# Relation adjacency build of a graph network: both bank copies on ScalarE, one-hots of four pairs in two comparisons

**Profile.** The page is one execution under the profiler, slowest core; times in us unless marked ns, Lnnn a source line. Parts: engine busy times, 40 slices in busy tenths (PEclk is TensorE's granted clock), DMA queues, the critical chain, the costliest instruction groups (busy, mean ns, idle before and its releaser), DMA issues.

```text
span 7382.3 us, 95103 instructions
## 1 busy us (share of the span) xinstructions
PE 5100.1 (69%) x35932; PEld 3189.8 (43%) x35932; DVE 2881.2 (39%) x8139; ACT 1023.3 (14%) x2385; POOL 3605.2 (49%) x3575
## 2 busy tenths in 40 slices
PE   2777699945555555555555346888888868888888
PEld 1455466623333333333333233444444544454444
DVE  5767651145555555555555221111111211111112
ACT  2444430011111111111111000000000000000000
POOL 4000000065556555555555664666666556666665
PEclk6888899956566666666666667999999989999999
DMA  2222225433333333333333333445445444444443
GB/s 73 120 86 86 114 100 226 185 116 101 98 101 98 101 97 98 107 89 109 91 107 93 87 96 129 150 156 173 148 158 160 143 153 137 142 142 141 139 145 103
DMA packets 428468, 904.12 MB, mean 122 GB/s; under 512 B 71170, under 2 KB 335116, under 8 KB 406124
## 3 DMA queue, kind: packets, MB, share of 16 engines
q0 software_dynamic: 169216, 348.44, 17.6%
q1 hardware_dynamic: 129028, 454.04, 16.9%
q10 hardware_dynamic: 129768, 95.53, 4.1%
HBM read 692.22 MB, written 205.05 MB: 122 GB/s over the span
## 4 chain that ended last, share of the span: by engine, by line
PE 44%; DVE 18%; issue 8%; another core or an unknown queue 7%; DVEq 1%; DMA 1%; SPq 0%; ACT 0%; POOL 0%; POOLq 0%
PE bank L1450 22%; PE bank L1408 9%; PE bank L1428 5%; DVE rel_hot L1679 4%; DVE stage L1560 4%; DVE lo_dense_hot L1678 3%; PE bank L1412 2%; PE bank L1495 2%; PE bank L1473 2%; DVE sums L1691 1%; DVE scaled L1730 1%; DVE type_scaled L1730 1%; DVE sums L1737 1%; PE bank L1521 0%
## 5 line engine op out<-in xcount | busy, mean ns | idle before, releaser
L1395 POOL DMA_INDIRECT messages<-table,src_rows x2552 | 2621.1, 1027 | 1773.1 <-PE bank L1412 802.7
L1450 PE MATMUL bank<-slices,pieces 128*128 128x384 fp8e4 x10290 | 1982.9, 337 | 366.4 <-issue 352.3
L1450 PEld LDWEIGHTS bank<-slices,pieces 128*128 128x128 bf16 x10290 | 990.6, 100 | 1206.3 <-issue 701.7
L1428 PE MATMUL bank<-rel_hot,lo_dense_hot 128*128 128x240 bf16 (+1 forms) x2688 | 651.6, 362 | 1093.3 <-DVE stage L1560 1013.5
L1395 POOL DMA_INDIRECT messages<-table,rel_rows x940 | 900.2, 958 | 557.1 <-issue 252.4
L1691 DVE TENSOR_TENSOR sums<-sums,bank 128x120 f32 x873 | 236.6, 271 | 2292.0 <-remote 1841.9
L1408 PE MATMUL bank<-group_hot,messages 128*128 128x120 bf16 x10476 | 911.3, 252 | 251.3 <-issue 132.9
L1408 PEld LDWEIGHTS bank<-group_hot,messages 128*128 128x128 bf16 x10476 | 817.7, 118 | 379.4 <-issue 227.4
L1428 PEld LDWEIGHTS bank<-rel_hot,lo_dense_hot 128*128 128x128 bf16 x2688 | 213.7, 111 | 1449.2 <-DVE stage L1560 1227.9
L1558 ACT CAST stage<-bank 128x500 fp8e4<-128x500 f32 x672 | 387.1, 576 | 2117.6 <-PE bank L1428 1992.0
L1377 POOL IOTA iota_rel_i<- 128x490 int32 x1 | 1.4, 1394 | 1355.0 <-DMA table<-typed_rows 1355.0
(11 more groups left out here) (251 smaller groups left out, 3656.5 us busy)
## 6 DMA issues: line engine op xcount, KB each, us to landing
slices<-relations_d SPq DMA_DIRECT2D x70, 1200.0 KB
slices<-relations_d SPq DMA_DIRECT2D x70, 1152.0 KB
adjacency_d<-adjacency SPq DMA_DIRECT2D x15, 4704.0 KB, 14.5
adjacency<-adjacency_d SPq DMA_DIRECT2D x15, 4704.0 KB, 14.9
relations_d<-stage ACTq DMA_DIRECT2D x84, 500.0 KB
messages<-table,src_rows POOLq DMA_INDIRECT x2552
relations_d<-stage ACTq DMA_DIRECT2D x84, 480.0 KB
inverse<-inverse_d SPq DMA_DIRECT2D x52, 640.0 KB
```

The source lines that it names most:

```text
L1395: pool.indirect_dma_start(messages[:, i % MESSAGES, t, 0:ROWS[v]], None, GATHERED[v], bass.IndirectOffsetOnAxis(ap=rows[:, e:e + 1], axis= ...
L1428: mm = pe.matmul(bank[REL_BANKS[n]][:, q * width:(q + 1) * width], lo_dense_hot[:, b % 2, m + q, :], hot, start=True, stop=True)
L1450: mm = pe.matmul(bank[DENSE_BANKS[K % 2]][:, 0:CHUNK], pieces[M % PIECE_RING][:, tile % PIECE_TILES, piece * P:(piece + 1) * P], slice_of_ ...
```

**Starting point.**

- median of 3 runs: 7379.1 us (7373.52 to 7383.02)
- the profiled execution's own time: 7384.1 us
- its span in the profile: 7382.3 us
- busy TensorE, VectorE, ScalarE, GpSimd: 69%, 39%, 14%, 49%
- first and last build matmul (line 1428): 1533.5 us, 4064.5 us
- TensorE's mean granted clock, 2500 to 3000 us: 0.64 of full speed

**Reference program.**

```python
def rgcn_conv(x, src, dst, etype, W, root, bias):
    seg = dst * R + etype                       # R = 5
    agg = jax.ops.segment_sum(x[src], seg, num_segments=n * R)
    cnt = jax.ops.segment_sum(jnp.ones((src.shape[0],), x.dtype), seg, num_segments=n * R)
    agg = jnp.where(cnt[:, None] > 0, agg / jnp.maximum(cnt, 1.0)[:, None], 0.0)
    return jnp.einsum('nrd,rdk->nk', agg.reshape(n, R, -1), W) + x @ root + bias

edge_index = jnp.stack([src, dst])              # sorted by dst
x = _layernorm(x + sage(x, edge_index))
h = concat([x, node_emb[node_type]])
h = relu(rgcn_conv(h, ..., W1, root1, b1))      # conv 0 of the kernel
h = relu(rgcn_conv(h, ..., W2, root2, b2))      # conv 1
x = _layernorm(x + relu(rgcn_conv(h, ..., W3, root3, b3)))   # conv 2
```

**Change tried.** ScalarE copies both banks of each couple, one after the other, in the half in which the couple is built, and issues the store of a stage right behind its last copy. VectorE no longer copies. The pair one-hots of a tick are made by two comparisons of two tensors (4 x 128 and 4 x 490 elements) instead of eight comparisons of a tensor with a column of scalars. For this each pair's codes are kept twice, as fp16, in the bytes that one fp32 took.

```diff
-        (rel_code, lo_plain), rel_code_end = lay(passed_end, ("rel_code", [P, DENSE_PAIRS], f32), ("lo_plain", [P, DENSE_PAIRS], f32))
+        (rel_code,), rel_code_end = lay(passed_end, ("rel_code", [P, DENSE_PAIRS, 2], f16))
...
-        def evict(engine, n, j):
+        def evict(act, n, j):
...
-            if n == 0:
-                engine.copy(to, from_bank, saturate=False).then_inc(rel_evicted[n], 1)
-            else:
-                engine.tensor_copy(to, from_bank, saturate=False).then_inc(rel_evicted[n], 1)
+            act.copy(to, from_bank, saturate=False).then_inc(rel_evicted[n], 1)
...
                         if 0 <= j < COUPLES:
-                            evict(act, 0, j)
-
-                        if j - 3 >= 0 and (j - 3) % STAGE_COUPLES == STAGE_COUPLES - 1 and j - 3 < COUPLES:
-                            store_stage((j - 3) // STAGE_COUPLES)
+                            for n in range(SLICES):
+                                evict(act, n, j)
+                            if j % STAGE_COUPLES == STAGE_COUPLES - 1:
+                                store_stage(j // STAGE_COUPLES)
...
-                for m in range(BATCH):
-
-                    vec.tensor_scalar(lo_dense_hot[:, b % 2, m, :], iota16[:, :], lo_dense[:, b * BATCH + m:b * BATCH + m + 1], None, ALU.is_equal)
-                    op = vec.tensor_scalar(rel_hot[:, b % 2, m, :], iota_rel[:, :], rel_dense[:, b * BATCH + m:b * BATCH + m + 1], None, ALU.is_equal)
+                pairs = slice(b * BATCH, (b + 1) * BATCH)
+                for hot, codes, iota, cols in ((lo_dense_hot, lo_dense, iota16, P), (rel_hot, rel_dense, iota_rel, REL_COLS)):
+                    op = vec.tensor_tensor(hot[:, b % 2, :, :].rearrange("p u (c t) -> p u c t", t=2),
+                                           iota[:, 0:cols].rearrange("p (c t) -> p c t", t=2).unsqueeze(1).broadcast_to([P, BATCH, cols // 2, 2]),
+                                           codes[:, pairs, :].unsqueeze(2).broadcast_to([P, BATCH, cols // 2, 2]), ALU.is_equal)
                 op.then_inc(rel_hot_made, 1)
...
-                    if v == 0 and 0 <= couple_at(half - 1) < COUPLES:
-                        evict(vec, 1, couple_at(half - 1))
```

More of the change, by code:

```diff
@@ L191, in resnorm_gnn @@
     inverse_of_d = dram("inverse_of_d", (RELATIONS, NODES_PADDED))
-    lo_d = dram("lo_d", (P, DENSE_PAIRS))
-    rel_d = dram("rel_d", (P, DENSE_PAIRS))
+    lo_d = dram("lo_d", (P, 2 * DENSE_PAIRS), f16)
+    rel_d = dram("rel_d", (P, 2 * DENSE_PAIRS), f16)
     relations_d = dram("relations_d", (CHUNKS_DENSE, P, RELATIONS, NODE_TILES * CHUNK // 2), bf16)
@@ L311, in resnorm_gnn @@
             ("stage", [P, 2, RELATIONS * NODE_TILES, STAGE_NODES], f8))
-        (lo_dense,), lo_dense_end = lay(weights_end, ("lo_dense", [P, DENSE_PAIRS], f32))
-        (rel_dense,), rel_dense_end = lay(CODES + NODES_PADDED * 4, ("rel_dense", [P, DENSE_PAIRS], f32))
+        (lo_dense,), lo_dense_end = lay(weights_end, ("lo_dense", [P, DENSE_PAIRS, 2], f16))
+        (rel_dense,), rel_dense_end = lay(CODES + NODES_PADDED * 4, ("rel_dense", [P, DENSE_PAIRS, 2], f16))
         (iota_rel_i,), iota_rel_end = lay(types_end + 2048, ("iota_rel_i", [P, REL_COLS], i32))
@@ L482, in keep_span @@
                     turned_codes = bank[CODE_BANKS[n]][:, 0:width // 2].bitcast(f16)
-                    if n == 0 and s >= FIRST_DENSE_SPAN:
-                        first = max(0, FIRST_DENSE_PAIR - s * SPAN)
-                        act.copy(lo_plain[:, SPAN_PAIRS[s]], turned_codes[:, first:width])
                     act.copy(to[:, cols, :], turned_codes.unsqueeze(2).broadcast_to([P, width, 2])).then_inc(span_kept, 1)
@@ L494, in keep_rel @@
                 turned_codes = bank[CODE_BANKS[0]][:, first // 2:(first + width) // 2].bitcast(f16)
-                act.copy(rel_code[:, cols], turned_codes).then_inc(rel_kept, 1)
+                act.copy(rel_code[:, cols, :], turned_codes.unsqueeze(2).broadcast_to([P, width, 2])).then_inc(rel_kept, 1)
             keep_span(0)
@@ L787, in sage_sync @@
                     sp.wait_ge(span_kept, 3 * SPANS)
-                    sp.dma_start(lo_d, lo_plain[:, :]).then_inc(dense_codes_out, 16)
+                    sp.dma_start(lo_d, lo_code[:, FIRST_DENSE_PAIR:PAIRS, :].rearrange("p n t -> p (n t)")).then_inc(dense_codes_out, 16)
                     sp.wait_ge(rel_kept, SPANS - FIRST_DENSE_SPAN)
-                    sp.dma_start(rel_d, rel_code[:, :]).then_inc(dense_codes_out, 16)
+                    sp.dma_start(rel_d, rel_code[:, :, :].rearrange("p n t -> p (n t)")).then_inc(dense_codes_out, 16)
                 if 2 <= s < CHUNKS + 2:
@@ L1288, in conv_sync @@
                 load_inverse(0, w)
-            sp.dma_start(lo_dense[:, :], lo_d).then_inc(dense_codes_in, 16)
+            sp.dma_start(lo_dense[:, :, :].rearrange("p n t -> p (n t)"), lo_d).then_inc(dense_codes_in, 16)
             for n in range(2):
                 sp.wait_ge(typed_out[n], 16 * len(range(n, CHUNKS, 2)))
-            sp.dma_start(rel_dense[:, :], rel_d).then_inc(dense_codes_in, 16)
+            sp.dma_start(rel_dense[:, :, :].rearrange("p n t -> p (n t)"), rel_d).then_inc(dense_codes_in, 16)
             sp.dma_start(x1_d, x1_T[:, :]).then_inc(x1_spilled, 16)
@@ L1546, in conv_tensor @@
                         dense(v, step)
-        def evict(engine, n, j):
+        def evict(act, n, j):
             u, m = divmod(j, STAGE_COUPLES)
-            engine.wait_ge(rel_psum, j * SLICES + n + 1)
+            act.wait_ge(rel_psum, j * SLICES + n + 1)
             if m == 0 and u >= 2:
-                engine.wait_ge(stage_out[u % 2], 16 * SLICES * (u // 2))
+                act.wait_ge(stage_out[u % 2], 16 * SLICES * (u // 2))
             rows = slice(RELATIONS * SLICE_FIRST[n], RELATIONS * (SLICE_FIRST[n] + SLICE_TILES[n]))
```

**Predicted.** The limit was taken to be the TensorE-VectorE loop, 3.0 us a tick, replaced by 0.9 us, with a GpSimd floor of 5.2 us; ticks of about 6.0 us save 336 x 1.5 = 500 us, giving 6880 us, between 6650 and 7100.

**Outcome.** Change in run time: -4.4%.

The kernel took 7057.25 us (median of 4 runs, 7050.09 to 7059.28) against 7380.02 us beside it: the ratio is 0.9562, 95% interval 0.9545 to 0.9579, so 323 us less. The profiled execution spans 7052.0 us.

What follows compares the result with a forecast made beforehand.

Steps and rivals of the forecast that it cites:

- Main cause: Build: TensorE's next build waits for VectorE's copy, 3.0 us a tick; the change takes two copies and the one-hots out.
- The one-hots: Pair one-hots on VectorE in the build: 2.3 us before, estimated 1.65 us a tick after, no TensorE wait in the same tick.
- the wait for ScalarE: Build: the second couple of a tick waits for the first's ScalarE copies, put at 0.9 us against the 3.0.
- The floor of the gathers: Build: GpSimd's busy time and time between issues set a floor of 5.2 us a tick; 6.3 us behind the last build.
- Longer VectorE instructions may stretch the gathers a little: Build: GpSimd's gathers may lengthen a little more beside longer VectorE instructions; no size given.
- The way to a slower kernel: Build: four copies strictly between their matmuls, 5.2 us plus some 3 us of group and window work: 8.2 us a tick, 7600 us.

**Why the prediction was right in direction and within its range, and where its sum was off.**

**Main cause, forecast and shown.** Before, TensorE's next build waited for VectorE's copy, which stood behind VectorE's additions and one-hots: 1001.9 us in 2500 us. With both copies on ScalarE this wait is gone. Moving the copies alone, with the store behind them (which was not tried apart), brought the ratio to 0.9602 (0.9579 to 0.9625); the whole change reached 0.9562 (0.9545 to 0.9579); the one-hots alone 0.9870 (0.9852 to 0.9889). The kernel is 323 us faster for the copies above all. The two gains do not add up (0.9602 x 0.9870 would be 0.948), because another limit comes first. What part TensorE's clock had is not separated: its mean in the build rose from 0.64 to 0.73 of full speed, and its busy time fell from 4.35 to 3.90 us a tick. But among the kernels with both copies on ScalarE the tick does not follow the clock: 6.50 us at 0.70, 6.71 us at 0.75.

**The one-hots well sized, the wait for ScalarE partly by luck.** The one-hots were put at 1.65 us a tick and took 0.406 + 1.159 = 1.57 us. Forecast was 0.9 us a tick in which the builds wait for ScalarE, as the second couple of a tick waits for the first's copies; the changed kernel shows 314.5 us in 326 ticks, 0.96 us. But some 190 of these 314.5 us were waits for a copy that had itself waited for a late signal of TensorE (its matmuls are recorded as ended, and the engines that wait for them go on only several us later), which the forecast did not have. Where such signals were few or none the wait was smaller: 0.37 us a tick with GpSimd at most three groups ahead of TensorE, 0.60 us with only one gather of four.

**The floor of the gathers: the step that failed.** The sum expected ticks of 6.0 us (a tick is one group of four gathers) and 500 us saved; they took 6.65 us, and 323 us were saved (7057 us, inside the range of 6650 to 7100, near its upper end). The prediction took GpSimd's busy and issue time, 5.2 us for four gathers, as the floor, and added some waiting. But behind the last build of the kernel before, where nothing is built or copied, 205 gathers already took 323 us with all waits, 6.3 us for four, and the prediction quoted this and then went below it. That row was the nearer floor: every kernel with four gathers a tick and the copies on ScalarE had ticks of 6.49 to 6.76 us. With the one-hots left out the tick was still 6.49 us; with three of four gathers left out it was 4.49 us, and behind the build a group then took 3.0 us instead of 6.1. TensorE's mean granted clock was higher there (0.91 against 0.73); by its busy time, 3.3 against 3.9 us a tick, I estimate that this accounts for up to 0.6 of the 2.2 us. So of the 3.0 us a tick that the loop gave up, the gathers let 0.9 us through. Whether they do so by GpSimd's time, by their landing or through late signals is open.

**"Longer VectorE instructions may stretch the gathers a little": mis-sized, and not the limit by itself.** A gather grew from 1.073 to 1.251 us, 0.7 us for four. Cut into eight small comparisons of two tensors it was 1.334 us, so the kind of operand does it, not the length. But with the old one-hots and both copies on ScalarE a gather took 1.091 us and a tick 6.71 us: GpSimd's shorter time came back as waiting for TensorE's signals. So the stretch cost little while those waits stood in its place: with the pair one-hots left out altogether a gather took 1.010 us, and the tick was only 0.16 us shorter.

**The way to a slower kernel did not occur.** It was that the four copies of a tick run strictly between their matmuls and make a tick of 8.2 us. With one gather of four, all copies and builds fit in 4.49 us, so copies and matmuls do overlap; the two banks allow it.

**What stays open.** Where both copies are on ScalarE and four gathers a tick are issued, TensorE's signals at times reach the other engines 15 us and more after its matmuls are recorded; there are none with one gather of four, and none in the build before the change. The signals themselves are held: in eleven places of the changed build five of them come within 0.24 us, though TensorE's matmuls between the first and the last take over 3 us. Letting GpSimd run three groups ahead instead of six cut them from 568.9 to 119.4 us under the new one-hots (ratio 0.9511, interval 0.9495 to 0.9527), but not under the old ones (588.9 us, 0.9617). What holds them, and what part of the lateness is that matmuls are recorded too early, the traces do not tell. Gathers in another form were not tried.

**What to carry to other kernels.**

When a loop between two engines is cut, look for the next limit in a quieter stretch of the same kernel, and take the rate there with all its waits (here 6.3 us for four gathers behind the build), not the busy time of the engine that issues. To see whether an engine's work limits, leave most of it out once: three gathers of four less took the tick from 6.65 to 4.49 us, while leaving out the pair one-hots took it to 6.49 us. Then look at what else moved, as TensorE's clock did here. An engine whose instructions get shorter without the tick getting shorter was not the limit by its own time alone.

**What the hardware showed unexpectedly.**

- A gather issued by GpSimd takes 0.95 us beside an idle VectorE and 2.55 us beside three comparisons of two SBUF tensors in a row; it ends 0.82 us after the last of them. It is the start that counts: in the changed build the 343 gathers that began under such a comparison took 1.96 us in the mean, the other 977 took 1.00 us. With the pair one-hots made by comparisons with a scalar column the mean was 1.09 us, with them left out 1.01 us.
- Four gathers a tick gave 6.5 to 6.8 us in every variant with the copies on ScalarE, whether a gather took 1.01 or 1.33 us: GpSimd's own share of the stretch was between 78% and 96%, and part of the rest appeared as late signals of TensorE. In the case shown ScalarE, VectorE and GpSimd were released within 0.2 us of each other, 3.5 us after the end of GpSimd's last gather.
